# Attention with a mixture of experts: three score rows ahead of the transposes in each head's slot

### Which function is being tuned?

```python
q = (layernorm(x) @ Wq + bq)            # 8 heads of 128
k, v = split(layernorm(x) @ Wkv + bkv)  # one head, shared
q, k = q + pe, k + pe
scores = where(causal, q @ k.T * scale, lowest)
probs = softmax(scores)
x = x + concat_heads(probs @ v) @ Wo
x = x + experts(x)                      # top 2 of 9, SiLU gate
```

### Which lines change?

In each slot TensorE now issues score rows 0, 1 and 2 first, then the transposes of rows 0 and 1 of the head before, then score row 3, then the transposes of rows 2 and 3. ScalarE's copies of rows 0 and 1 move behind the exponential of row 0, and those of rows 2 and 3 behind that of row 1; the cast of the next head's queries now opens its slot. Score row 0 has a new wait, for the last mask of the head before, which frees the score banks.

```diff
@@ scores (TensorE)
                 if qt == 0:
+                    if not (isinstance(b, int) and b == 0 and h == 0):
+
+                        pe.wait_ge(dve_negs, 32 * b + 4 * h)
                     pe.wait_ge(dve_q, 8 * b + h + 1)
@@ body (TensorE)
                     if 0 < s < H - 2:
                         queries(b, s + 2)
+                    for qt in range(QT - 1):
+                        scores(b, s, qt, odd)
                     if behind:
                         transposes(*prev, 0)
                         transposes(*prev, 1)
-                    scores(b, s, 0, odd)
-                    scores(b, s, 1, odd)
+                    scores(b, s, 3, odd)
                     if behind:
                         transposes(*prev, 2)
-                    scores(b, s, 2, odd)
-                    if behind:
                         transposes(*prev, 3)
-                    scores(b, s, 3, odd)
@@ body (ScalarE)
-                    if behind:
-                        evacuate(*prev, 0, first)
-                        evacuate(*prev, 1, first)
                     if 0 < s < H - 1:
                         queries(b, s + 1)
                     if s == 4 and not first:
                         normed(b - 1)
+                    exps(b, s, 0)
+                    if behind:
+                        evacuate(*prev, 0, first)
+                        evacuate(*prev, 1, first)
+                    exps(b, s, 1)
                     if behind:
                         evacuate(*prev, 2, first)
-                    exps(b, s, 0)
-                    exps(b, s, 1)
-                    if behind:
                         evacuate(*prev, 3, first)
                     exps(b, s, 2)
                     exps(b, s, 3)
```

### Where does the old version spend its time?

The page is one execution under the profiler, slowest core; times in us unless marked ns, Lnnn a source line. Parts: engine busy times, 40 slices in busy tenths (PEclk is TensorE's granted clock), DMA queues, the critical chain, the costliest instruction groups (busy, mean ns, idle before and its releaser), DMA issues.

```text
span 673.5 us, 14143 instructions
## 1 busy us (share of the span) xinstructions
PE 615.3 (91%) x4031; PEld 545.0 (81%) x4032; DVE 512.2 (76%) x1703; ACT 392.1 (58%) x1127; POOL 262.3 (39%) x246
## 2 busy tenths in 40 slices
PE   4999999999989999987999999999997999999930
PEld 3788788888878888876888888887897999999930
DVE  5787798888969888894889798899677555565625
ACT  3678567767656776764677568666643444444410
POOL 3764422352162235215312521622546544434420
PEclk9999999999989999998999999999998999999985
DMA  9127000000010000001000000101113222222239
GB/s 279 57 59 171 1 2 1 18 18 1 2 33 1 0 16 17 0 3 32 5 1 5 29 1 1 33 1 33 34 52 100 64 63 62 59 56 67 59 110 288
DMA packets 42163, 30.91 MB, mean 46 GB/s; under 512 B 5008, under 2 KB 39536, under 8 KB 42096
## 3 DMA queue, kind: packets, MB, share of 16 engines
q1 hardware_dynamic: 37456, 20.51, 11.9%
q0 software_dynamic: 4352, 8.99, 3.9%
q10 hardware_dynamic: 288, 0.66, 0.3%
HBM read 17.93 MB, written 12.21 MB: 45 GB/s over the span
## 4 chain that ended last, share of the span: by engine, by line
PE 56%; issue 17%; DVE 9%; POOL 6%; SPq 4%; DMA 3%; ACT 3%; POOLq 0%; DVEq 0%; ACTq 0%
PE bank L507 9%; PE bank L511 9%; PE bank L508 9%; PE bank L771 6%; PE bank L589 6%; PE bank L605 5%; PE bank L610 4%; POOL qT L406 4%; PE bank L760 3%; DVE pr L1068 3%; POOL xs_dram L395 2%; SPq L370 2%; PE bank L745 1%; ACT pr L856 1%; PE bank L570 1%
## 5 line engine op out<-in xcount | busy, mean ns | idle before, releaser
L406 POOL TENSOR_TENSOR qT<-qT_in,qT 128x512 fp32r<-128x512 f32 x64 | 85.1, 1330 | 217.6 <-ACT qT L851 216.0
L856 ACT ACTIVATE pr<-pr,nmax 128x128 f32<-128x128 f32 (+3 forms) x256 | 142.4, 559 | 38.1 <-DVE nmax L1055 36.0
L864 ACT COPY pT<-bank 128x128 f32<-128x128 f32 (+3 forms) x256 | 105.6, 423 | 82.8 <-PE bank L589 80.8
L1055 DVE CUSTOM_DVE_ANT_0 pr<-bank,cst 128x128 f32<-128x128 f32 (+3 forms) x256 | 117.3, 489 | 46.7 <-PE bank L511 41.4
L589 PE MATMUL bank<-cst,pr 128*128 128x128 f32 x640 | 104.0, 275 | 5.8 <-issue 5.5
L1068 DVE TENSOR_SCALAR pr<-pr,rinv 128x128 f32<-128x128 f32 (+3 forms) x256 | 102.1, 443 | 2.3
L482 POOL DMA_INDIRECT y_dram<-pr,wgu_in x72 | 69.5, 965 | 79.8 <-ACT pr L952 76.5
L605 PE MATMUL bank<-pT,vw 128*128 128x384 f32 (+2 forms) x384 | 94.8, 383 | 0.0
L589 PEld LDWEIGHTS bank<-cst,pr 128*128 128x128 f32 x640 | 78.9, 141 | 19.1 <-issue 9.1
L605 PEld LDWEIGHTS bank<-pT,vw 128*128 128x128 f32 x384 | 71.0, 190 | 24.1
L507 PE MATMUL bank<-kT,qT 128*128 128x256 f32 (+2 forms) x192 | 81.1, 422 | 1.5 <-POOL qT L406 1.1
(11 more groups left out here) (152 smaller groups left out, 1227.2 us busy)
## 6 DMA issues: line engine op xcount, KB each, us to landing
wgu_in<-xs_dram SPq DMA_DIRECT2D x72, 65.0 KB, 1.8
x_all<-L_attn_x SPq DMA_DIRECT2D x8, 256.0 KB, 5.3
pT<-y_dram SPq DMA_DIRECT2D x8, 256.0 KB, 5.2
vw<-y_dram SPq DMA_DIRECT2D x8, 256.0 KB, 5.3
out<-x_all SPq DMA_DIRECT2D x8, 256.0 KB, 4.8
wgu_in<-L_ffn_Wg SPq DMA_DIRECT2D x9, 176.0 KB, 2.3
wgu_in<-L_ffn_Wu SPq DMA_DIRECT2D x9, 176.0 KB, 2.5
wd_sb<-L_ffn_Wd SPq DMA_DIRECT2D x2, 576.0 KB, 6.2
```

Source lines behind the costliest of these rows:

```text
L406: pool.tensor_tensor(qT[1][:, h % 2, :], qT_in[:, h % 2, :], qT[0][:, h % 2, :].bitcast(F32), ALU.subtract).then_inc(pool_ql, 1)
L856: act.activation(p, p, ACT.Exp, bias=nmax[:, h % 2, qt:qt + 1], scale=-1.0, accum_out=rsum[:, h % 2, qt:qt + 1]).then_inc(act_p, 1)
L864: act.copy(pT[:, h % 2, 0:qt + 1, qt * 128:(qt + 1) * 128], t_bank[qt % 2][:, 0:(qt + 1) * 128].rearrange("p (k q) -> p k q", q=128)).then ...
L1055: dve.tensor_tensor_reduce(out=pr[:, h % 2, PR[qt]:PR[qt + 1]], in0=s_bank[qt], in1=cst[:, C_MASK + T - w:C_MASK + T], scale=-SCALE, scala ...
```

### How long did it take before?

| | before |
|---|---|
| device time, median of 3 runs | 671.47 us (671.19 to 671.84) |
| the profiled execution's own time | 675.48 us |
| its span in the trace | 673.5 us |
| TensorE matmuls busy, whole span | 615.3 us (91%) |
| VectorE busy | 512.2 us (76%) |
| ScalarE busy | 392.1 us (58%) |
| GpSimd busy | 262.3 us (39%) |
| granted TensorE clock, mean | 0.971 |

### What was expected?

The prediction took TensorE to bound the attention part, its matmuls busy 54.12 of 55 us. It summed 671 + 42 (idle in every slot) + 15 (late masks) = 728 us, range 700 to 752.

### Faster or slower?

The kernel now needs 7.0% more time.

| | before | after |
|---|---|---|
| device time, median | 671.65 us | 721.58 us |
| ratio, 95% interval | | 1.0704 (1.0662 to 1.0746) |
| the profiled execution's own time | 675.48 us | 723.01 us |
| TensorE matmuls busy | 615.3 us (91%) | 631.2 us (88%) |
| granted TensorE clock, mean | 0.971 | 0.969 |

The change made the kernel 50 us slower by the medians and 47 us by the ratio, whose interval is 45 to 50 us. In the changed kernel line 592 holds the transposes (589 before), 608 the first part of the attention product (605), 857 the exponentials (856), 865 ScalarE's copies (864), 1055 the masks as before.

The account below looks back on a forecast made before the run.

Parts of the forecast that it names:

- The first term: Each slot, score row 1 to attention product: ScalarE chain 2.86 us against 2.20 of TensorE work; 42 us over 64 slots.
- The second term: Slots with other VectorE work: late mask 0 delays the product through exponential 0; about 2 us a sequence, 15 us in all.
- The other side: Slot starts: earlier scores let VectorE start early, hiding the chain; only former idle time regained, about 668 us; faster: chance 0.03.

### Why the prediction came out right, and where it was wrong inside

A slot is the work on one head of one sequence, 64 in all; copy 2 is ScalarE's copy of the transposed row 2 of the head before, and mask 0 and exponential 0 belong to score row 0 of the head at hand.

**What bounds.** The prediction held that TensorE, busy for 54.12 of 55 us, left next to nothing to win, and that the change could only make it wait. That stood: in the same stretch it was busy for 49.97 us afterwards, and the kernel went from 671.65 to 721.58 us where 728 were forecast.

**The main cause.** ScalarE's copies of the transposed rows stand behind the exponentials of the next head. With copies 0 to 2 put ahead of exponential 0 again and TensorE's new order kept, the kernel took 688.92 us: 33 of the 50 us come from that one thing. Two links make them. First, a late mask now stops TensorE: copy 0 waits for exponential 0, that for mask 0, and the transposes of row 2 need the bank that copy 0 empties. In a slot in which VectorE first worked at the layer-norm statistics of another sequence, mask 0 came 1.67 us after the weight loads of score row 1, and the weights of the transposes waited 1.38 us. Second, the four copies now lie between mask 0 and exponential 3, and so in a round of VectorE and ScalarE (mask 0, exponentials, normalisation up to row 3, VectorE's other work, next mask 0). An extra ScalarE copy of 0.61 us ahead of exponential 3 cost 32 us over 64 slots, about 21 of them by lengthening this round and some 6 by falls of TensorE's clock in slot 6; the same copy ahead of exponential 0 cost nothing. An extra VectorE operation of 0.42 us a slot cost 21 us, against 13 us in the kernel before.

**The rest.** About 17 us (14 by the ratio) stay even with those copies early. The largest part that the trace shows is in the first slot of each sequence, where score row 1 now comes before GpSimd has finished its part of the queries: its matmuls idle 9.9 us for it in all, 1.1 us in the kernel before. That slot grew by 1.08 of the 2.05 us a sequence. Besides, only the transposes of row 3 now lie between those of row 2 and the attention product, copy 2 can't start before the transposes of row 2, and the weight loads of the product wait 0.37 us for it in half of the slots, 13.1 us in all; but slots 2 and 3, which have this wait, changed by 0.05 and -0.15 us only. Neither wait was taken away alone, so how the 17 us divide isn't shown.

**The first term, 0.66 us of idle in every slot for the longer way through ScalarE to the product, 42 us.** Near in size where it applies, but by another way and in too few slots. The prediction led the way from mask 0 through exponential 0, copies 0 and 1, exponential 1 and copy 2, 2.86 us from score row 1 to the product, with TensorE waiting only at the product. In slot 7, where mask 0 comes early, the product did start 2.73 us after the same point, but the way goes through TensorE itself: copy 0, the transposes of row 2, copy 2. Exponential 1 lengthens nothing: it fits, 0.52 us long, into the 0.58 us between the begin of the row-2 transposes and the earliest copy 2, and with copy 2 ahead of it the kernel took 741.33 us, 20 more. The prediction also read the old trace wrongly when it said that no copy lay in its first 1.40 us: mask 0 began at 200.90 and exponential 0 only at 201.44, as ScalarE's copy of row 2 (201.07, 0.48 us long) drained, 0.54 us later, where it is 0.33 us after the change. That copy was thus counted twice, in part. The length came out near all the same; what the term had wrong in size is "every slot". With a mask in time TensorE's weight loads wait 0.18 us at the transposes, and 0.37 us at the product only in slots 0 to 3, 0.55 us together; in slots 4 to 7 other TensorE work (logits, projections, ranks) lies ahead of the product. Slot 7 grew by only 0.09 us. Summed, these waits are 2.9 us a sequence, 23 us where 42 were put.

**The second term, late masks, 15 us.** Right in mechanism, too small in size. Over a sequence the masks are 5.8 us later than the 0.47 us of slot 7, and this goes in full into the waits at the transposes' weights: 46 us. The prediction took the 1.0 us delay of one slot, put 2 us on a sequence, and missed that the change also makes VectorE late, as its round got longer by the copies. Both figures are counted at weight loads, and together they are more than the 45 us by which the slots grew, because weight loads run ahead of the matmuls (where they waited 1.38 us, the matmuls waited 0.95) and TensorE had idle times before that are gone now (the weight loads of the product's second part waited 10.1 us in all for copies before, 0.0 after). But even if the first term's 23 us counted in full, 22 of the 45 would be left for the late masks, more than the 15. So one term was too high and the other too low, and that their sum of 57 us lies close to the 50 measured is in part luck. The sum also had no term for the wait of score row 1 for GpSimd, 3.8 us in the changed kernel against 1.1.

**The other side.** A time of 668 us was to come if scores ahead of the transposes let VectorE start early enough. (The idle 0.88 us in 55, over the 460 us of the attention part, are 7 us, so this case should have read 664 us.) They do start it early: with little VectorE work ahead, it idles 0.81 us before mask 0. But in slots 1 to 4 and 6 it arrives from its other work with no idle time to speak of, so an earlier score helps nothing there.

**What was expected of the experiments and failed.** Copy 3 behind exponential 2 was to save 20 us and saved nothing, because VectorE's wait moved on to exponential 3. Copy 2 ahead of exponential 1 was to save 12 us and cost 20, because ScalarE then idles for the transposes and runs the exponentials later. ScalarE's new order alone was put at 790 us and took 830 us or more, because score row 2 and its mask queue behind the same wait.

### What carries over to other kernels?

On an engine that works in order, a copy that the busiest engine waits for belongs ahead of work whose input may be late; put behind it, it turns every delay of a third engine into a wait of the busiest one. A chain read from an old trace has to be cleaned of what stood in it by accident before new steps are added to it. And a suspected round is tested cheaply by adding the same small operation at two places of an engine's order: here 0.61 us cost about 0.5 us in each of five slots of eight inside the round, and nothing outside. Before the cost of such an added operation is read, the slots in which TensorE's clock fell have to be counted apart, as one that waits longer can lose more to the clock than to the wait.

### What did the runs show of the hardware that was not expected?

The granted TensorE clock fell in two slots 4 of the changed kernel, of the first and of the last sequence, where it does not fall in the kernel before. The one in the first sequence (stretches of the changed kernel; columns as in the windows above):

```profile
50.60:51.80 1.20, 0.98 (x7) 0.75 (x7) 1.20 (x5) 1.20 (x6) 0.00 (x0) 1.00 0.87 276
51.80:55.70 3.90, 3.87 (x14) 3.12 (x15) 1.80 (x7) 2.31 (x6) 1.51 (x2) 0.56 0.00 1
56.30:60.00 3.70, 3.70 (x28) 3.44 (x27) 2.31 (x9) 2.28 (x8) 1.77 (x2) 1.00 0.22 52
```

```profile
50.69 0.75 PEld L592 LDWEIGHTS bank<-cst,pr 128*128 128x128 f32 x7 [2.75 <-ACT pT L865]
...
51.83 2.69 PE L608 MATMUL bank<-pT,vw 128*128 128x384 f32 x6 [0.16 <-ACT pT L865]
```

Ahead of the transposes TensorE's weight loads had idled 2.75 us; they ran at the full 2.4 GHz, then the granted clock went to 0.56 on average, mostly the lower level of 1.2 GHz, while the product ran: its first part took 2.69 us instead of the 1.56 us of other slots. A few us later the clock was back. The other fall, in slot 4 of the last sequence, came behind a wait of only 1.90 us (0.51 from 502.60 to 506.00), while slots 6, with waits of 2.10 us, kept the full clock: the length of one wait alone doesn't tell which slot falls. With the extra ScalarE copy ahead of exponential 3 the waits of slot 6 grew to 2.6 us, and the clock then fell to half in four of its six middle sequences and not in the two others, behind waits as long; each fall made the slot 1.6 us longer. With the extra copy ahead of exponential 0 the clock falls in neither of the two slots 4, and they took 8.7 and 8.4 us instead of 10.4 and 10.0: by an estimate from these lengths, each of the two falls cost about 1.7 us. The Trainium skill, "TensorE: Matmul & The Clock Gate", Part 1, says that throttled is the default state and activity releases it; that these falls came behind waits agrees with it. Falls of the clock cost little in the change itself, whose whole profile has a mean of 0.969 against 0.971, and more in the kernel with the extra copy ahead of exponential 3, with 0.959.
